# W1's two loads issued from ScalarE's queue, and fewer dummy matmuls around the first transposes, in an FFN-attention-FFN kernel

**Profiler page.** How to read it: one execution, slowest core, us unless ns; L and a number is a source line. 1 busy time by engine, 2 the same in 40 slices (tenths; PEclk the granted TensorE clock), 3 DMA queues, 4 the chain that set the end, 5 groups by cost and what they waited for, 6 DMA issues and landing times.

```text
span 90.1 us, 3034 instructions; the slowest of 8 cores (89.5 to 91.1 us)
## 1 busy us (share of the span) xinstructions
PE 79.6 (88%) x1255; PEld 61.4 (68%) x1255; DVE 72.2 (80%) x258; ACT 62.9 (70%) x128; POOL 34.7 (39%) x69
## 2 busy tenths in 40 slices
PE   4959999999899599879799999997999999999450
PEld 1327878998797365658486768666678999999310
DVE  4458999899999969897976399488689999868860
ACT  6756579765989989999799799978242824764320
POOL 5343305005032369769022999539603020000330
PEclk9999999999999999999999999999999999999975
DMA  1799200000000000000000000000000000000113
GB/s 24 125 253 273 104 4 7 0 0 0 0 11 0 0 0 7 4 7 0 0 0 7 0 7 0 7 0 4 7 0 0 0 7 0 0 0 0 58 59 116
DMA packets 1965, 2.46 MB, mean 27 GB/s; under 512 B 224, under 2 KB 1600, under 8 KB 1952
## 3 DMA queue, kind: packets, MB, share of 16 engines
q1 hardware_dynamic: 1952, 2.28, 9.5%
HBM read 1.76 MB, written 0.52 MB: 25 GB/s over the span
## 4 chain that ended last, share of the span: by engine, by line
PE 46%; DVE 34%; ACT 9%; DMA 3%; issue 2%; POOL 2%
PE ps L518 26%; PE ps L297 14%; DVE hl L247 4%; DVE xn_sb L98 4%; DVE kl L434 3%; DMA x_sb<-x 3%; DVE ff_zs_sb L237 2%; ACT xn_sb L108 2%; PE ps L301 2%; ACT G L489 2%; ACT hh L273 2%; POOL ff_rs L117 2%; DVE ff_bn L82 2%; DVE att_bn L82 1%; DVE ff_zs_sb L240 1%
## 5 line engine op out<-in xcount | busy, mean ns | idle before, releaser
L489 ACT ACTIVATE G<-ps 128x768 f32<-128x768 f32 x32 | 24.4, 811 | 2.1 <-PE ps L518 1.7
L508 POOL TENSOR_SCALAR_AFFINE_SELECT G<-G 128x512 f32<-128x512 f32 x32 | 19.7, 645 | 9.6 <-ACT G L489 9.4
L117 POOL TENSOR_TENSOR ff_rs<-ff_ve,neg_half 128x2 f32<-128x2 f32 x8 | 6.1, 756 | 16.2 <-DVE ff_ve L90 16.2
L518 PE MATMUL ps<-G,vf 128*32 128x256 f32 (+1 forms) x256 | 12.3, 329 | 0.0
L247 DVE SCALAR_TENSOR_TENSOR hl<-ps,hh 128x512 f16<-128x512 f32 x16 | 10.6, 684 | 0.9 <-ACT hh L273 0.7
L273 ACT ACTIVATE hh<-ps 128x512 f16<-128x512 f32 x16 | 8.8, 595 | 2.8 <-PE ps L297 2.6
L297 PE MATMUL ps<-w2h,hh 128*128 128x155 f16 x64 | 10.1, 231 | 0.1
L297 PE MATMUL ps<-w2l,hh 128*128 128x155 f16 x64 | 10.1, 231 | 0.0
L518 PEld LDWEIGHTS ps<-G,vf 128*32 128x32 f32 x256 | 7.2, 109 | 3.7 <-POOL G L508 0.5
L518 PE MATMUL ps<-qh,kh 32*128 32x256 f16 (+1 forms) x128 | 8.2, 246 | 1.0 <-DVE kl L434 0.2
L288 POOL TENSOR_TENSOR x_sb<-x_sb,y_sb 128x256 f32<-128x256 f32 x4 | 3.0, 744 | 14.9 <-ACT y_sb L276 14.9
(11 more groups left out here) (131 smaller groups left out, 209.5 us busy)
## 6 DMA issues: line engine op xcount, KB each, us to landing
x_sb<-x SPq DMA_DIRECT2D x4, 128.0 KB, 3.9
out_x<-x_sb SPq DMA_DIRECT2D x4, 128.0 KB, 2.1
aw_in<-attention SPq DMA_DIRECT2D x1, 384.0 KB, 5.7
second_in<-second SPq DMA_DIRECT2D x1, 310.0 KB, 5.2
stack_in<-stack SPq DMA_DIRECT2D x1, 192.0 KB, 4.9
first_in<-first SPq DMA_DIRECT2D x1, 141.5 KB, 4.6
first_in<-first SPq DMA_DIRECT2D x1, 128.0 KB, 5.0
stack_in<-stack SPq DMA_DIRECT2D x1, 48.0 KB, 5.3
```

Source lines behind the costliest of these rows:

```text
L117: e.tensor_tensor(self.rs[:, s, :], self.ve[:, s, :], self.m.neg_half[:, :], ALU.pow).then_inc(self.rstd, 1)
L489: e.activation(m.G[:, b % 2, p, :, 0:SW], self.score_pair(b, p), ACT.Square, bias=1.0, scale=0.25 / (WS * WS)).then_inc(self.squares, 1)
L508: e.affine_select(out=g, in_=g, compare_op=ALU.is_ge, fill=0.0, base=0, pattern=[[0, SP], [1, P]], channel_multiplier=-1).then_inc(self.ma ...
L518: return e.matmul(out, lhsT, rhs, start=start, stop=stop, skip_group_check=True, **kw)
```

**Timings so far.**

| | us |
|---|---|
| time, median of 3 runs | 92.52 (92.17 to 92.75) |
| profiled execution, its own time | 92.92 |
| its spans, first to last instruction, eight cores | 89.5 to 91.1 |
| mean granted TensorE clock, dies 0 and 1 | 0.990 and 0.987 |

**Computes.**

```python
def mole(x, W, b, A, Bm, Rw):
    gates = softmax(x @ Rw)                          # 3 experts
    z = einsum('bsd,edr->ebsr', x, A) * gates        # rank 8 each
    return x @ W + b + einsum('ebsr,erh->bsh', z, Bm) / 8

def ffn(x):                                          # 128 -> 512 -> 128
    return mole(relu(mole(x, W1, b1, A1, B1, R1)), W2, b2, A2, B2, R2)

x = x + 0.5 * ffn(layernorm(x))
x = x + attention(layernorm(x))                      # 2nd-order Taylor features, causal
x = x + 0.5 * ffn(layernorm(x))
```

**Patch.** The two `dma_start` of `first_in` go from SyncE's queue to ScalarE's, ahead of all its other instructions. Between the first transposes 5 dummy matmuls stand for 11, before the first adapter transpose 4 for 6, and before the third transpose 3 for 4 (12 for 21 in all). The names `FW` and `SW2` are other names for the same sizes.

```diff
@@ SyncE
             load_x(0)
             load_x(1)
-            sp.dma_start(first_in[:, 0:ZW + HID // 2], first[:, 0:ZW + HID // 2]).then_inc(first_there, 16)
-            sp.dma_start(first_in[:, ZW + HID // 2:], first[:, ZW + HID // 2:]).then_inc(rest_there, 16)
             sp.dma_start(stack1_in[:, :], stack1).then_inc(stack1_there, 16)
@@ ScalarE
+            act.dma_start(first_in[:, 0:FW + HID // 2], first[:, 0:FW + HID // 2]).then_inc(first_there, 16)
+            act.dma_start(first_in[:, FW + HID // 2:], first[:, FW + HID // 2:]).then_inc(rest_there, 16)
             act.wait_ge(warm_made, 1)
             zero_values(1)
             zero_values(0)
@@ TensorE
             warm_up(10, 7, 2 * LEN)
             pe.wait_ge(ff1.xn_act, 1)
             f1.xT(0)
-            warm_up(11, 7)
+            warm_up(5, 7)
             pe.wait_ge(ff1.xn, 1)
             f1.xT(1)
...
             f1.hidden_lo(1, 0)
-            warm_up(6, 7)
+            warm_up(4, 7)
             pe.wait_ge(ff1.zs, 1)
             f1.zsT(1, 0)
             f1.hidden_lo(0, 0)
             f1.zsT(1, 1)
-            warm_up(4, 7)
+            warm_up(3, 7)
             pe.wait_ge(ff1.xn_act, 2)
             f1.xT(2)
```

More of the change, by code:

```diff
@@ L28 @@
 SW = LEN + P
+FW, SW2 = ZW, YW
 SP = 4
@@ L622, in program @@
         m.x = sb("x_sb", [P, BATCH * ST * D], F32)
-        first_in = sb("first_in", [P, ZW + HID], F32)
-        second_in = sb("second_in", [P, HC, YW], F32)
+        first_in = sb("first_in", [P, FW + HID], F32)
+        second_in = sb("second_in", [P, HC, SW2], F32)
         stack1_in = sb("stack1_in", [SK, HID], F32)
@@ L871, in _ @@
             dve.wait_ge(w1_hi, 1)
-            low_part(m.w1l[:, 0:256], m.w1h[:, 0:256], first_in[:, ZW + 0:ZW + 256], WS, w1_made)
+            low_part(m.w1l[:, 0:256], m.w1h[:, 0:256], first_in[:, FW + 0:FW + 256], WS, w1_made)
             dve.tensor_scalar(m.arh[:, :], first_in[:, 0:ZW], WS * WS, None, ALU.mult).then_inc(ar_hi, 1)
@@ L880, in _ @@
             dve.wait_ge(w1_hi, 2)
-            low_part(m.w1l[:, 256:512], m.w1h[:, 256:512], first_in[:, ZW + 256:ZW + 512], WS, w1_made)
+            low_part(m.w1l[:, 256:512], m.w1h[:, 256:512], first_in[:, FW + 256:FW + 512], WS, w1_made)
             dve.wait_ge(ff1.xT_hi, 2)
@@ L899, in _ @@
             dve.wait_ge(w2_hi, 1)
-            low_part(m.w2l[:, :, :], m.w2h[:, :, :], second_in[:, :, :], WS, w2_made)
+            low_part(m.w2l[:, :, :], m.w2h[:, :, :], second_in[:, :, 0:YW], WS, w2_made)
             dve.wait_ge(ff1.xT_hi, 3)
@@ L1127, in _ @@
             act.wait_ge(first_there, 16)
-            act.activation(m.w1h[:, 0:256], first_in[:, ZW + 0:ZW + 256], ACT.Copy, scale=WS).then_inc(w1_hi, 1)
+            act.activation(m.w1h[:, 0:256], first_in[:, FW + 0:FW + 256], ACT.Copy, scale=WS).then_inc(w1_hi, 1)
             act.activation(m.ident16[:, :], m.ident32[:, :], ACT.Copy).then_inc(ident16, 1)
@@ L1133, in _ @@
             act.wait_ge(w1_hi, 1)
-            act.activation(m.w1h[:, 256:512], first_in[:, ZW + 256:ZW + 512], ACT.Copy, scale=WS).then_inc(w1_hi, 1)
+            act.activation(m.w1h[:, 256:512], first_in[:, FW + 256:FW + 512], ACT.Copy, scale=WS).then_inc(w1_hi, 1)
             act.wait_ge(ff1.xT_ps, 2)
@@ L1142, in _ @@
             act.wait_ge(second_there, 16)
-            act.activation(m.w2h[:, :, :], second_in[:, :, :], ACT.Copy, scale=WS).then_inc(w2_hi, 1)
+            act.activation(m.w2h[:, :, :], second_in[:, :, 0:YW], ACT.Copy, scale=WS).then_inc(w2_hi, 1)
             act.wait_ge(ff1.shift, 2)
```

**After the run.** The kernel now needs 1.7% more time.

The changed kernel takes 94.47 us (median of 6 runs) against 92.64 us for the kernel before in the same comparison: ratio 1.017, 95% interval 1.013 to 1.021, so slower. Ratios here leave disturbed executions out; medians of all runs do not, so the two need not divide exactly. The profiled execution took 94.03 us, with core spans of 89.9 to 91.4 us.

The account below looks back on a forecast made before the run. The prediction took the kernel to be bound by one chain from x(0)'s landing through the dummies between the first two transposes. Sum: 92.52 - 0.61 + 0.3 = 92.2 us, range 91.5 to 92.9.

Parts of the forecast that it names:

- Five dummies instead of eleven let the second transpose start 0.61 us earlier.: Between the first two transposes: six fewer dummies, about 0.64 us; VectorE takes xl(1) at 8.23, not 8.84: 0.61 us earlier.
- The gain goes through to the end.: After the start: gates and the rest hang on xl(1), engines run in fixed order, so the 0.61 us counts fully.
- The W1 loads were not awaited before, so an earlier issue gains nothing.: W1 loads at the start: they had landed before they were needed, so their earlier issue gains nothing directly.
- the check that ScalarE has room for two issues: ScalarE at the start: two issues of about 0.43 us fit, as 1.18 us idle precede its first normalisation at 5.05.
- W1 beside x(0) costs 0.3 us, and nothing else is added to the sum.: Head of the chain: 141.5 KB of W1 beside x(0), 0.5 us of transfer at 273 GB/s, charged as 0.3 us.
- A later x(0) leaves TensorE idle and at the lower level, for 93.3 us.: TensorE at the start: lower level about a microsecond longer, first hidden matmuls at half rate, about 93.3 us.

**Why the prediction was wrong.**

The forecast was 92.2 us, within 91.5 to 92.9; measured were 94.47 us, 1.7% above the kernel before. Forecast was a gain of 0.3 us, and the ratio stands for a loss of about 1.6 us.

**The main cause.** The two W1 loads (141.5 and 128 KB), issued from a second queue at the same moment as x(0), make x(0) land later. x(0) heads the chain of the whole kernel, and its statistics start at 3.70 us instead of 3.10 in the median core, 4.24 in the worst. TensorE, whose first dummies end at 5.2 to 5.7 us, is then idle for 0.8 to 1.9 us, and on four of eight cores the first hidden matmuls run at the 1.2 GHz level: on three it had not left that level before the idle time, on one the granted clock fell from 1.00 to 0.50 after it. With the loads moved and all dummies kept, the kernel took 94.06 us; with only the dummies cut, 92.54 us. Two more 512-column dummies ahead of the first transpose, which bridge the idle time, brought the whole change to 93.23 us (ratio 1.006).

Point by point:

- *Five dummies instead of eleven let the second transpose start 0.61 us earlier.* That dummies held it up was right, but only on some cores, and the size was not right. With the dummies cut alone the first logits came 0.44 us earlier in the median. The forecast rests on core 3, one of three (1, 3 and 7) on which the first transpose took 0.69 us, the lower level, and the second started 0.54 to 0.81 us after VectorE's normalisation had ended. On the other five it started 0.06 to 0.19 us after that end, as on core 0 (7.00 + 0.63 = 7.63, then 7.75):

```profile
7.00 0.63 DVE L98 SCALAR_TENSOR_TENSOR xn_sb<-x_sb,ff_mv,ff_rs 128x128 f32<-128x128 f32 x2
...
7.75 0.40 PE L301 MATMUL ps<-ident,xn_sb 128*128 128x128 f32 x2
```

- *The gain goes through to the end.* It did not: of 0.44 us at the first logits, 0.2 were left in the median core span and nothing measurable in the time (ratio 1.000, 0.997 to 1.004). Where the rest went was not tried.
- *The W1 loads were not awaited before, so an earlier issue gains nothing.* Right on seven of eight cores; on core 4 ScalarE waited 0.2 us for it. Right too was the check that ScalarE has room for two issues: its first normalisation still waited about 0.8 to 1.5 us for VectorE.
- *W1 beside x(0) costs 0.3 us, and nothing else is added to the sum.* This is the step that failed. The delay was named, but its size was a guess at half of the transfer of one of the two loads. x(0) came 0.6 us later in the median core, and the latest core went from 3.36 to 4.24 us; the metric is the slowest of eight.
- *A later x(0) leaves TensorE idle and at the lower level, for 93.3 us.* This was given as the way to the other side and is what happened, but the sum had nothing for it. Its price of about 1.1 us over the forecast was close to what was measured: two more dummies ahead of the first transpose took back 1.16 points of the ratio, about 1.1 us. The 93.3 us came out too low because they still held the gain of 0.61 us and the delay of 0.3. With no gain, 0.6 us of delay and 1.1 us for the level the terms add up to about 94.2 us; that is a sum made afterwards, from the runs. I blamed the fewer dummies in part, but the loads moved alone lose as much (ratio 1.015 against 1.017), with core 7 at the lower level behind all eleven.

That the second queue in itself did not make x(0) late was shown with the kernel before: two loads of 1 KB in ScalarE's queue beside x(0) left it at 3.18 us, while 384 KB put it at 4.74 us and the time at 96.78 us. And a late x(0) is enough: with only x(1) issued ahead of it in the old queue the time was 94.98 us.

The Trainium skill, "DMA: Bandwidth & Descriptors", section "Issuing engines are not separate DMA queues", states that loads started by different engines run on the same 16 DMA engines and interleave. The trace agrees: between 2.4 and 3.0 us the two queues of core 0 moved 96 and 84 packets. But it also shows that a rate shared between two loads is not the whole delay. Core 0 from 0 to 2.4 us, before and after (packets, MB, share of 16 engines):

```profile
q1 hardware_dynamic: 112, 0.11, 16.5%
```

```profile
q1 hardware_dynamic: 27, 0.03, 7.4%
q10 hardware_dynamic: 2, 0.00, 0.6%
```

By then the queue that holds x(0) had moved 27 packets instead of 112, and the new one only 2. Over the eight cores it was 0 to 55 packets instead of 108 to 151, with at most 18 in the new queue. With the loads of 1 KB it was 90 to 138, with the load of 384 KB 3 to 47. So both queues started slowly, before W1's packets could take much; by 3.5 us the two together had moved more on core 0 than the one before, 0.39 MB against 0.30. Nor is the slow start all of it: with W1 issued 0.44 us later, at 1.24 us, 85 to 130 packets had moved by 2.4 us and x(0) was still late (3.68 us in the median). What holds the landing back in detail is open.

**What to carry to other kernels.**

Look first at which load heads the chain, and be wary of issuing anything large beside it from another queue: the W1 loads landed sooner that way (3.1 us after issue instead of 4.6), x(0) later, and x(0) was the one waited for. Holding the second load back is no cure in itself: with W1 issued at 2.17 us, behind larger loads in the other queue, it was ready at 8.13 us instead of about 6, and the kernel took 96.17 us. One queue, in the order in which the loads are needed, was the best of the orders tried. Dummy matmuls are worth what they bridge: two more in the wait for the first real data brought the cores at the lower level from four to none, while all eleven behind the first transpose left two there. Price a contention by the slowest core, not by the middle one, and read a stretch on all cores before a sum rests on it.

**What the runs showed of the hardware.**

- ScalarE's DMA issues did not wait for a table load or an activation that stands ahead of them: the load meant for 2.2 us was issued at 1.24, during the table load (0.80 to 2.08 us), and the activation ran at 2.10. A wait for VectorE's memsets, put between them, held the load back to 2.17 us.
- The same VectorE operation, 128 x 27 float32 to float16, took 0.17 us or 0.72 us. In the kernel before, core 3 and then core 0:

```profile
6.61 0.17 DVE L873 TENSOR_SCALAR arh<-first_in 128x27 f16<-128x27 f32 x1
```

```profile
6.91 0.72 DVE L873 TENSOR_SCALAR arh<-first_in 128x27 f16<-128x27 f32 x1
6.92 0.38 POOL L738 MEMSET vl<- 128x64 f16 x1
```

The long record lasts until the memsets are over (the second one ran from 7.00 to 7.59 us on core 0). On core 4, where it began at 7.17 us amid the same memsets, it took 0.45 us, to 7.62. In the run that held the W1 loads back to 2.17 us it came 0.8 us or more after the end of the memsets, and took 0.17 or 0.18 us on all eight cores. The Trainium skill, "SBUF — State Buffer", section "Who interferes with whom", says that VectorE, in its two-port modes, and GpSimd contend for a shared pair of ports as an exclusive lock, the loser waiting for the whole instruction. The lengths fit that, but no row says in which mode the operation ran. The long record cost nothing that can be seen: VectorE's normalisation behind it started 0.09 us after it did and took 0.63 us on core 0, against 0.61 us on core 3.
- How late x(0) may be before the level is lost is not one number. With the loads of 1 KB three cores had x(0) at 3.39, 3.42 and 3.43 us; the first two ran their hidden matmuls at the lower level, the third at the upper. What set them apart was not tried.
